# Routing of the first expert layer in two passes, with the block names divided between two engines

### Which function is being tuned?

```python
logits = x @ gate_w.T                      # 16 experts
scores = softmax(logits); topk_w, topk_idx = top_k(scores, 2)
cw = sum(one_hot(topk_idx, E) * topk_w[..., None], axis=1)
g, u = einsum('td,eid->tei', x, wg), einsum('td,eid->tei', x, wu)
y = einsum('ted,te->td', einsum('tei,edi->ted', silu(g) * u, wd), cw)
y = y + (silu(x @ swg.T) * (x @ swu.T)) @ swd.T      # shared expert
```

### Which lines change?

Ranks are no longer taken lot by lot: `route` keeps the chosen experts of all lots. After the last lot come the totals and the bases of the experts; the bases and the counts are then added up in PSUM for sixteen tiles at a time, which gives the slots, and VectorE picks them out, half by half. Block and place are turned to bf16 before the marks, and the numbers that they are compared with are bf16 too. Of the eight block names of a lot GpSimd makes four in one instruction and ScalarE four. The order of the first products of the shared expert changes slightly. In the diff, the declaration of semaphores, some shapes and constants are left out.

```diff
@@ -1729,6 +1729,7 @@
 FIRST_LOTS = 2
 TOKENS = LOT * P
 PAIRS = LOT * TOPK
+POOLED = PAIRS // 2
 
 
 class Router:
...
         self.picks = s.sb("route_picks", [P, NT, TOPK, E], BF16)
-        self.chosen = s.sb("route_chosen", [P, 2, LOT + 1, E], BF16)
+        self.chosen = s.sb("route_chosen", [P, LOTS2 + 1, LOT + 1, E], BF16)
...
+        self.tile = s.sb("route_tile", [P, NT, TOPK], BF16)
+        self.place = s.sb("route_place", [P, NT, TOPK], BF16)
+        self.column_b = s.sb("route_column_b", [P, P], BF16)
+        self.number_b = s.sb("route_number_b", [P, M], BF16)
...
+        pool.iota(block.rearrange("p (j k) -> p j k", k=TOPK), pattern=[[P, NT], [B * T, TOPK]], base=0,
+                  channel_multiplier=0).then_inc(const, 1)
+        pool.wait_ge(const, 10)
         pool.tensor_copy(self.numbers[:], self.numbers_i[:]).then_inc(const, 1)
+        pool.tensor_copy(self.column_b[:], column).then_inc(const, 1)
+        pool.tensor_copy(self.number_b[:], number).then_inc(const, 1)
...
@@ -1801,7 +1808,7 @@
 
     def route(self, dve, lot, tiles, logits, ps):
         m, E = self.m, self.m.n
-        chosen, shape = self.chosen[:, lot % 2], [P, LOT, TOPK, E]
+        chosen, shape = self.chosen[:, lot], [P, LOT, TOPK, E]
         dve.wait_ge(logits, lot + 1)
         dve.tensor_copy(m.logit[:, tiles, :], ps[:, 0:LOT * E].rearrange("p (j e) -> p j e", e=E)).then_inc(self.logit_kept, 1)
         for i in range(LOT):
@@ -1817,59 +1824,63 @@
                           ALU.add).then_inc(self.both_ready, 1)
         dve.wait_ge(self.both_ready, 2 * lot + 1)
         with self.nc.allow_low_precision(reason="whole numbers, none over NT"):
-            dve.tensor_reduce(self.chosen[:, (lot + 1) % 2, 0, :], chosen.rearrange("p j e -> p e j"), AX.X,
+            dve.tensor_reduce(self.chosen[:, lot + 1, 0, :], chosen.rearrange("p j e -> p e j"), AX.X,
                               ALU.add).then_inc(self.both_ready, 1)
-
-    def ranks(self, pe, lot, ps):
-        E = self.m.n
-        chosen, at = self.chosen[:, lot % 2], LOT * E
-        pe.wait_ge(self.both_ready, 2 * lot + 1)
-        pe.matmul(ps[:, at:at + LOT * E], self.triangle[:], chosen[:, 1:LOT + 1, :].rearrange("p j e -> p (j e)"), start=True, stop=False)
-        for j in range(LOT):
-            last = pe.matmul(ps[:, at + j * E:at + LOT * E], self.ones[:], chosen[:, j, None, :].to_broadcast([P, LOT - j, E]),
-                             start=False, stop=(j == LOT - 1))
-        last.then_inc(self.ranked, 1)
-
-    def take_rank(self, dve, lot, tiles, ps):
-        E = self.m.n
-        ranks = ps[:, LOT * E:2 * LOT * E].rearrange("p (j e) -> p j e", e=E)
-        dve.wait_ge(self.ranked, lot + 1)
-        dve.tensor_tensor(self.part[:], self.picks[:, tiles], ranks[:, :, None, :].to_broadcast([P, LOT, TOPK, E]),
-                          ALU.mult).then_inc(self.rank_read, 1)
-        dve.wait_ge(self.rank_read, lot + 1)
-        self.then(dve, dve.tensor_reduce(self.rank[:, tiles, :], self.part[:], AX.X, ALU.add))
 
     def totals(self, pe, ps):
         pe.wait_ge(self.both_ready, 2 * LOTS2)
-        pe.wait_ge(self.rank_read, LOTS2)
-        pe.matmul(ps[:, 0:self.m.n], self.ones[:], self.chosen[:, LOTS2 % 2, 0, :], start=True, stop=True).then_inc(self.totalled, 1)
-
-    def slots(self, dve, ps):
+        pe.matmul(ps[:, 0:self.m.n], self.ones[:], self.chosen[:, LOTS2, 0, :], start=True, stop=True).then_inc(self.totalled, 1)
+
+    def bases(self, dve, ps):
         m, E = self.m, self.m.n
-        first = self.room[:, 0:NT * TOPK * E].rearrange("p (j k e) -> p j k e", k=TOPK, e=E)
         dve.wait_ge(self.totalled, 1)
         self.then(dve, dve.tensor_scalar(self.whole_i[:], ps[:, 0:E], float(P - 1), None, ALU.add))
         self.then(dve, dve.tensor_scalar(self.whole_i[:], self.whole_i[:], 7, None, ALU.arith_shift_right))
         self.then(dve, dve.tensor_copy(self.whole[:], self.whole_i[:]))
         self.then(dve, dve.tensor_tensor_scan(m.end[:], self.unit[:], self.whole[:], 0.0, ALU.mult, ALU.add))
-        self.then(dve, dve.tensor_tensor(self.base[:], m.end[:], self.whole[:], ALU.subtract))
-        self.then(dve, dve.tensor_tensor(first, self.picks[:], self.base[:, None, None, :].to_broadcast([P, NT, TOPK, E]), ALU.mult))
-        self.then(dve, dve.tensor_reduce(self.start[:], first, AX.X, ALU.add))
-        self.then(dve, dve.scalar_tensor_tensor(self.slot_i[:], self.start[:], float(P), self.rank[:], ALU.mult, ALU.add))
-        self.then(dve, dve.tensor_scalar(self.tile_i[:], self.slot_i[:], 7, None, ALU.arith_shift_right))
+        dve.tensor_tensor(self.base[:], m.end[:], self.whole[:], ALU.subtract).then_inc(self.based, 1)
+
+    def ranks(self, pe, half, ps):
+        E, lots = self.m.n, LOTS2 // 2
+        own = slice(lots * half, lots * half + lots)
+        slots = ps[:, 0:lots * LOT * E].rearrange("p (a j e) -> p a j e", j=LOT, e=E)
+        pe.wait_ge(self.based, 1)
+        pe.matmul(slots, self.ones[:], self.base[:, None, None, :].to_broadcast([P, lots, LOT, E]), start=True, stop=False)
+        pe.matmul(slots, self.triangle[:], self.chosen[:, own, 1:LOT + 1, :], start=False, stop=False)
+        for j in range(LOT):
+            last = pe.matmul(slots[:, :, j:LOT, :], self.ones[:], self.chosen[:, own, j, None, :].to_broadcast([P, lots, LOT - j, E]),
+                             start=False, stop=(j == LOT - 1))
+        last.then_inc(self.ranked, 1)
+
+    def take_slots(self, dve, half, ps):
+        E, tiles = self.m.n, slice(NT // 2 * half, NT // 2 * (half + 1))
+        part = self.room[:, 0:NT // 2 * TOPK * E].rearrange("p (j k e) -> p j k e", k=TOPK, e=E)
+        slots = ps[:, 0:NT // 2 * E].rearrange("p (j e) -> p j e", e=E)
+        dve.wait_ge(self.ranked, half + 1)
+        for k in range(TOPK):
+            dve.tensor_tensor(part[:, :, k, :], self.picks[:, tiles, k, :], slots, ALU.mult).then_inc(self.rank_read, 1)
+        dve.wait_ge(self.rank_read, TOPK * (half + 1))
+        self.then(dve, dve.tensor_reduce(self.slot[:, tiles, :], part, AX.X, ALU.add))
+
+    def split(self, dve):
+        self.then(dve, dve.tensor_copy(self.slot_i[:], self.slot[:]))
+        dve.tensor_scalar(self.tile_i[:], self.slot_i[:], 7, None, ALU.arith_shift_right)
         self.then(dve, dve.tensor_scalar(self.place_i[:], self.slot_i[:], P - 1, None, ALU.bitwise_and))
+        dve.tensor_copy(self.tile[:], self.tile_i[:])
+        self.then(dve, dve.tensor_copy(self.place[:], self.place_i[:]))
 
     def mark(self, dve, lot, tiles):
         M = self.m.tiles
-        places = self.place_i[:, tiles, :].rearrange("p j k -> p (j k)")
-        of_tiles = self.tile_i[:, tiles, :].rearrange("p j k -> p (j k)")
+        places = self.place[:, tiles, :].rearrange("p j k -> p (j k)")
+        of_tiles = self.tile[:, tiles, :].rearrange("p j k -> p (j k)")
         if lot >= 2:
+            dve.wait_ge(self.block_named, lot - 1)
             dve.wait_ge(self.row_named, lot - 1)
-        dve.tensor_tensor(self.at_tile[:, lot % 2], self.number[:, None, :].to_broadcast([P, PAIRS, M]),
+        dve.tensor_tensor(self.at_tile[:, lot % 2], self.number_b[:, None, :].to_broadcast([P, PAIRS, M]),
                           of_tiles[:, :, None].to_broadcast([P, PAIRS, M]), ALU.is_equal).then_inc(self.tile_marked, 1)
         if lot >= 2:
             dve.wait_ge(self.entered, lot - 1)
-        dve.tensor_tensor(self.at_place[:, lot % 2], self.column[:, None, :].to_broadcast([P, PAIRS, P]),
+        dve.tensor_tensor(self.at_place[:, lot % 2], self.column_b[:, None, :].to_broadcast([P, PAIRS, P]),
                           places[:, :, None].to_broadcast([P, PAIRS, P]), ALU.is_equal).then_inc(self.place_marked, 1)
 
     def name_rows(self, act, lot):
@@ -1878,17 +1889,27 @@
             act.wait_ge(self.entered, lot - 1)
         M = self.m.tiles
         act.activation(self.named[:, lot % 2, :, 0:M], self.at_tile[:, lot % 2], ACT.Copy, scale=self.row1[:, 0:1])
-        for n in range(PAIRS):
+        for n in range(POOLED, PAIRS):
             j, k = divmod(PAIRS * lot + n, TOPK)
             last = act.activation(self.named[:, lot % 2, n, M:2 * M], self.at_tile[:, lot % 2, n, :], ACT.Copy,
                                   scale=float(P * j + B * T * k))
         last.then_inc(self.row_named, 1)
 
+    def name_blocks(self, pool, lot):
+        M = self.m.tiles
+        pool.wait_ge(self.tile_marked, lot + 1)
+        if lot >= 2:
+            pool.wait_ge(self.entered, lot - 1)
+        pool.tensor_tensor(self.named[:, lot % 2, 0:POOLED, M:2 * M], self.at_tile[:, lot % 2, 0:POOLED],
+                           self.block[:, PAIRS * lot:PAIRS * lot + POOLED, None].to_broadcast([P, POOLED, M]),
+                           ALU.mult).then_inc(self.block_named, 1)
+
     def enter(self, pe, lot, ps):
         pe.wait_ge(self.place_marked, lot + 1)
         pe.wait_ge(self.row_named, lot + 1)
+        pe.wait_ge(self.block_named, lot + 1)
```

(55 more changed lines are left out.)

### What does the profiler show before the change?

How to read it: one execution, slowest core, us unless ns; L and a number is a source line. 1 busy time by engine, 2 the same in 40 slices (tenths; PEclk the granted TensorE clock), 3 DMA queues, 4 the chain that set the end, 5 groups by cost and what they waited for, 6 DMA issues and landing times. The chain is left out here.

```text
span 1368.5 us, 31168 instructions
## 1 busy us (share of the span) xinstructions
PE 1112.7 (81%) x9996; PEld 930.2 (68%) x9996; DVE 805.4 (59%) x2727; ACT 661.1 (48%) x1471; POOL 550.5 (40%) x765
## 2 busy tenths in 40 slices
PE   4629787799989776767999999938899998779992
PEld 3518654688767665545888988925566665679991
DVE  5674498233477784584455454555746564568775
ACT  2432375344556653633455455523555554346651
POOL 3510134111343452002566666430235656666660
PEclk9759999555899998898999999967999997699995
DMA  2111001100000000820111111131400000222216
GB/s 79 39 31 32 6 16 46 28 15 10 14 9 10 2 1 3 359 84 16 36 44 42 42 42 41 33 97 32 155 2 17 23 20 28 66 68 80 72 47 190
DMA packets 68763, 67.66 MB, mean 49 GB/s; under 512 B 22864, under 2 KB 61392, under 8 KB 67360
## 3 DMA queue, kind: packets, MB, share of 16 engines
q1 hardware_dynamic: 58240, 44.74, 10.7%
q0 software_dynamic: 10400, 21.35, 5.1%
HBM read 44.65 MB, written 21.93 MB: 49 GB/s over the span
## 5 line engine op out<-in xcount | busy, mean ns | idle before, releaser
L1516 POOL DMA_INDIRECT m_xn<-xn_scratch,m_source x79 | 78.1, 989 | 153.6 <-DVE m_source L1903 81.9
L1323 POOL TENSOR_TENSOR a_z<-a_y,a_peak 128x16 f32<-128x16 f32 (+31 forms) x64 | 67.6, 1057 | 152.5 <-DVE a_peak L1236 124.5
L1485 ACT ACTIVATE m_w_up<-m_up 128x512 f32 x150 | 94.2, 628 | 48.4 <-PE c_ps_e L1465 29.4
L2538 DVE TENSOR_REDUCE c_peak<-c_ps_s 128x2 f32<-128x256 f32 (+1 forms) x128 | 65.5, 554 | 83.2 <-PE c_ps_s L2862 82.9
L1229 DVE SCALAR_TENSOR_TENSOR a_y<-a_y,a_ps_row 128x1 f32<-128x1 f32 (+51 forms) x256 | 72.6, 284 | 65.0 <-PE a_ps_row L1070 58.4
L1488 ACT ACTIVATE m_w_down<-m_down 128x512 f32 x150 | 93.3, 622 | 23.9 <-PE c_ps_s L1475 6.8
L1536 ACT ACTIVATE m_xn<-m_ps_g 128x512 f32<-128x512 f32 x79 | 46.6, 590 | 112.7 <-remote 80.1
L1465 PE MATMUL m_ps_g<-m_ext,m_w_up 128*128 128x128 f32 x632 | 87.2, 281 | 14.7 <-DVE m_xn L1557 12.9
L2355 POOL TENSOR_SCALAR_AFFINE_SELECT c_e<-c_e 128x256 f32<-128x256 f32 x128 | 49.1, 408 | 121.9 <-ACT c_e L2442 121.7
L1521 POOL DMA_INDIRECT ys_scratch<-m_xn,m_target x79 | 77.8, 985 | 38.4 <-issue 20.7
L1465 PEld LDWEIGHTS m_ps_g<-m_ext,m_w_up 128*128 128x128 f32 x632 | 77.4, 193 | 22.2 <-issue 17.1
(11 more groups left out here) (443 smaller groups left out, 3050.5 us busy)
## 6 DMA issues: line engine op xcount, KB each, us to landing
relu_xin<-xs_scratch SPq DMA_DIRECT2D x71, 64.5 KB
m_up<-in_m_gate SPq DMA_DIRECT2D x2, 2048.0 KB, 22.4
m_up<-in_m_up SPq DMA_DIRECT2D x2, 2048.0 KB, 26.8
m_down<-in_m_down SPq DMA_DIRECT2D x2, 2048.0 KB, 24.5
m_y<-ys_scratch SPq DMA_DIRECT2D x16, 256.0 KB, 5.0
a_qx<-q_scratch SPq DMA_DIRECT2D x160, 16.0 KB
c_rows<-ys_scratch SPq DMA_DIRECT2D x10, 256.0 KB
xc<-in_x SPq DMA_DIRECT2D x4, 512.0 KB, 5.6
```

What stands on the lines that cost most here:

```text
L1323: pool.tensor_tensor(z[:, g % ZR, :, 0:wide], y[:, at:at + GROUP, 1:wide + 1], peak[:, g % 2, :, None].to_broadcast([P, GROUP, wide]), ALU ...
L1485: act.activation(w_up[0][:, u % 2, :], m.up[0][:, e, :], ACT.Copy).then_inc(self.placed[0], 1)
L1516: pool.indirect_dma_start(xin[:, j % XR, :], None, xs_dram, bass.IndirectOffsetOnAxis(m.source[:, j:j + 1].bitcast(U32), 0)).then_inc(load ...
L2538: dve.tensor_reduce(peak[:, b % 2, tile, half, pair[0]:pair[1] + 1, HD], ps_s[:, :, 0:P] if tile == 0 else ps_s[:, :, P:SPAN], AX.X, ALU.m ...
```

### How fast was the old version?

| | |
|---|---|
| time, median of 3 runs | 1361.55 us (1351.91 to 1370.17) |
| profiled execution: time, span | 1370.17 us, 1368.5 us |
| granted TensorE clock, mean | 0.872 of full |
| TensorE busy | 1112.7 us (81%) |
| VectorE busy | 805.4 us (59%) |
| ScalarE busy | 661.1 us (48%) |
| GpSimd busy | 550.5 us (40%) |

### Did it help?

Faster: a run takes 1.9% less time than it did.

The changed kernel took 1354.37 us (median of 12 runs, 1330.64 to 1359.04); the kernel before, run beside it, 1362.13 us (median of 12, 1342.62 to 1375.04). The medians differ by 7.8 us, a factor of 0.9943; the measured ratio is 0.9806 with a 95% interval of 0.9711 to 0.9902. That ratio is formed from the shortest runs of each kernel alone (two of twelve of the changed one, 1330.64 and 1331.88 us, against seven of the one before, worked back from the ratio), which is why it lies so far from the ratio of the medians. By the whole sets of times the change made the kernel faster: none of its twelve times lies above 1359.04 us, ten of the twelve before lie above 1361.

A forecast was written before the change was run, and what follows sets the result against it. The prediction saw the change act inside about 85 us of 1368.5, with two lots' names, entries and next products in series. Its sum, 0 + 5 us off 1361.55, gave near 1356 us, range 1343 to 1366.

The forecast's parts named there:

- The counts: Routing up to the first mark: last counts about 3 us earlier, near 9 us to the first mark, which stays put.
- The names: Block names, first mark to list: four ScalarE copies per lot instead of eight, some 0.65 us per lot, about 5 us.
- The step that failed: Behind the finished lists: everything that follows was to move up by the same about 5 us.
- The rival: Marks and slot pass: GpSimd and VectorE slow each other, slots take 3 us more, near 1364 us; no separate chance given.

### Why was the prediction right or wrong?

The main cause of the gain is the division of the block names between GpSimd and ScalarE. The kernel before with that alone took 1353.46 us (median of 10), the whole change 1354.37, the kernel before 1362; the two routing passes alone, with bf16 marks and all names on ScalarE, took 1363.24. Stages are counted below in us behind the layer's start (the load of the router's weights): the last count of chosen experts, the first mark, the list (the finished list of sources) and the first product of the experts.

- **The direction and the place were right.** 1356 us was forecast, the median came at 1354.37, inside the range. But the forecast called the gain 5 us and the comparison by ratio gave 0.9806, 26 us. No trace has 26 us at the change: counted from the layer's start, the end comes 10.6 us earlier (804.4 and 808.5 us against 818.3 and 815.8), and when the changed kernel was timed again the ratio was 1.0086 while the medians again differed by 7.3 us. The rest is scatter ahead of the layer, whose start lay between 528 and 552 us in traces of the same kernel.
- **The counts: the gain was put too small, the cost nearly right, the net 1.3 us off.** Of 9 us of work and waiting that leave VectorE the forecast credited 3, without a row for that share; the last count came 4.6 us earlier (36.2 and 36.8 against 41.3 and 40.9 us), and with the two passes alone as early (36.8). From it to the first mark near 9 us were forecast; it took 9.7 and 9.6, against 6.3 before. The first mark thus moved by 1.3 us, forecast 0. The passes alone were worth 0.5 us at the list and nothing at the end. In that cost, 1.5 us for picking out the slots of one half were said to scale from 0.29 us for 128 elements; in proportion its 1,024 elements would be 2.3 us. It took 1.5 us (594.06 to 595.57), so the figure was right without following from its row.
- **The names: the sum right, in part by luck.** About 5 us were forecast, and from the first mark to the list it went from 35.4 us to 30.1, 5.3 us. A round of two lots fell from 7.2 to 5.9 us, 0.65 per lot as reckoned by issue. But lot zero gained nothing up to the next activation (7.0 us before and after), where 0.65 was counted; there GpSimd finished 0.2 us behind ScalarE. The middle round made up for it: it fell from 9.4 and 9.3 to 7.6 us, more than the 1.3 counted.
- **The step that failed: "What follows starts when the lists are done, so it moves up by as much."** It moved up by more. From the list to the first expert product it took 20.2 us before and 16.5 after (means of two traces each); with the names divided alone 16.9, with the passes alone 20.3. So 3.7 us were won behind the list, beside the 5 forecast, and by the names again. The forecast had taken this stretch as fixed; its clock and its waits were not. First, 1.4 us: with ScalarE's work shorter, TensorE's idle time ahead of lot seven's entry was 2.08 us and not 2.75, and the next pair of products ran at the full granted clock, where it had run at 0.61 (0.59 with the passes alone), so that VectorE's last multiply came 1.4 us sooner behind the list. At this place the two went together in every trace, but no run changed the idle time alone, and in the middle round of the changed kernel a pair behind idle times of 2.07 and 0.62 us was slow all the same. Second, 1.5 us: VectorE's last sums stand beside GpSimd's gathers, and a sum waits there although its product is done: 3.3 and 3.8 us before, 2.0 us with the names alone divided, 2.0 and 2.1 in the two traces of the whole change. With the gathers held back until the sums were done, the wait fell to 0.04 us, so the gathers cause it. The wait was shorter after the change because it ended earlier against the gathers: the sum began 8.8 or 7.4 us behind the start of the first gather, not 11.8, and its product was done at 6.8 us and not at 8.0 to 8.5. What in the gathers holds the sum, and what sets these places, is open. The last 0.8 us are one trace's: the last product ran in 2.02 us in one of the two after, in 3.58 in the other, and in 3.45 and 3.75 before.
- **The rival did not come.** It was that GpSimd's multiplies and VectorE's marks slow each other and the slots cost 3 us more than counted. The two do slow each other (below), but ScalarE is still the last to finish in each round of two lots, and the way from the last count to the first mark was 0.6 us over its 9.

Sum of what the traces show: 1.3 + 5.3 + 3.7 = 10.3 us at the first expert product, 10.6 at the end; the medians show 7.8 and 7.3, with runs that scatter by more than 20 us.

### What carries over to other kernels?

In a ring of engines that work in series, the one whose busy time adds to every round is the place to take work from, even when its share of the span is below one half: here 48%. A sum that stops where the next stage starts misses what sits between them: read the clock and the idle times up to the first instruction of the next stage. When whole times scatter by 20 us and the change is worth 8, take the stages from a common mark in two traces of each kernel, and compare medians of all runs.

### What did the hardware show that was not expected?

GpSimd's multiply and VectorE's marks exclude each other. The timeline of the changed kernel:

```profile
601.76 1.22 DVE L1883 TENSOR_TENSOR route_at_place<-route_column_b,route_place 128x1024 bf16<-128x1024 bf16 x1
601.92 1.63 POOL L1903 TENSOR_TENSOR route_named<-route_at_tile,route_numbers 128x316 bf16<-128x316 bf16 x1 [1.43 <-DVE route_at_tile L1879]
602.90 1.33 DVE L1879 TENSOR_TENSOR route_at_tile<-route_number_b,route_tile 128x632 bf16<-128x632 bf16 x1
604.15 1.21 DVE L1883 TENSOR_TENSOR route_at_place<-route_column_b,route_place 128x1024 bf16<-128x1024 bf16 x1
604.30 1.63 POOL L1903 TENSOR_TENSOR route_named<-route_at_tile,route_numbers 128x316 bf16<-128x316 bf16 x1 [0.75 <-DVE route_at_tile L1879]
```

The mark by place begins first and keeps its 1.22 us. GpSimd's multiply ends 0.57 us behind it (602.98 to 603.55, and again 605.36 to 605.93), so 1.06 of its 1.63 us look like waiting. The mark by block that begins in the midst of it takes 1.33 us, not 0.82, and ends 0.68 us behind it; where ScalarE makes all the names, none of the eight takes over 0.82. A sum of VectorE with one input in PSUM is not held up: beside the first multiply (598.87 to 600.49) it took 0.68 us (599.84 to 600.52), as elsewhere. The Trainium skill, page "SBUF — State Buffer", section "Who interferes with whom", states that a VectorE instruction with two SBUF inputs contends with a GpSimd instruction that reads SBUF, and that the later one blocks until the earlier is done; the trace agrees, by these numbers, though no run here has GpSimd's multiply without a mark beside it.

The marks did not become faster in bf16: 1.22 us for 1,024 elements and 0.82 us for 632, as in fp32. The Trainium skill, page "VectorE: DVE Perf Modes", section "What auto-detection actually checks", gives the double rate for two inputs only if every tensor is 16-bit with step ±1; the marks read one operand repeated along the row, and the trace agrees, though no run here gave them an operand without that repeat.

A sum of VectorE can begin 0.6 to 3.8 us late beside GpSimd's gathers, with no row that says why: its idle time is put down to an old transfer or to "remote". Holding the gathers back took the wait away. It does not meet every instruction there: in the kernel before, a sum and two multiplies that VectorE did beside the same gathers (637.36, 639.71 and 641.42 us) began within 0.05 us of what they needed.
